# Late layer-norm work of a feed-forward/attention/feed-forward kernel: one piece of VectorE's per slot, by a table

### What does this kernel compute?

```python
x = x + 0.5 * ffn(layernorm(x))
x = x + attn(layernorm(x))
x = x + 0.5 * ffn(layernorm(x))

def attn(x, Q, K, VO):                       # 16 heads, rank 64
    xq = einsum('btd,hrd->bthr', x, Q)
    xk = einsum('bud,hrd->buhr', x, K)
    scores = einsum('bthr,buhr->bthu', xq, xk) / sqrt(128)
    return einsum('bthu,bud,hde->bte', softmax(scores), x, VO)

def ffn(x, ...):                             # 3 blocks, 128 -> 128 -> 128
    for blk in range(3):
        y = qlora_linear(h, ...); y = norm(y, gamma, beta); y = gelu(y)
        h = qlora_linear(y, ...) + h
```

### What does the change do?

1. Offsets become a table: for each batch and each part of its late work, the slots. The two-slot parts (add the feed-forward result, statistics, split of the turned tokens) no longer share a slot of VectorE with another part. Before, counting slots modulo 16, VectorE had split and statistics in slot 5, split and seed in slot 6, and adding and statistics in slot 11.
2. VectorE now ends a norm's moments with the four `bn_aggr`; the `+ eps` and the seed are done by GpSimd, in the first of now six parts of its Newton work. Each part still has at most three operations.
3. GpSimd does `xn_low` of batch 0 before `vo_low`, and no longer waits for the moments of batch 0 ahead of `vo_low`.

```diff
-        def attn_slot(n):
-            return 16 * (n - 1) - 6 if n > 1 else -3
-
-        def ffn_slot(m):
-            return 16 * (m + 1) + 4
...
+        PARTS = 6
+
+        def two(k):
+            return [k, k + 1]
+
+        def attn_slots(n):
+
+            if n == 1:
+                return {"post": two(-3), "stats": two(-2), "means": [-1], "newton": [-1, -1, 0, 0, 1, 1],
+                        "apply": two(4), "halves": two(5), "turn": two(6), "low": two(12)}
+            k = 16 * n - 21
+            return {"post": two(k), "stats": two(k + 2), "means": [k + 4], "newton": list(range(k + 5, k + 11)),
+                    "apply": two(k + 11), "halves": two(k + 13), "turn": two(k + 13), "low": two(k + 17)}
+
+        def ffn_slots(m):
+            k = 16 * (m + 1) + 3
+            return {"stats": two(k), "means": [k + 2], "newton": list(range(k + 3, k + 9)), "apply": two(k + 9),
+                    "turn": two(k + 11)}
...
                 if part == 0:
-                    if seeded(kind, b) > 1:
-                        pool.wait_ge(nrstd_ready, seeded(kind, b) - 1)
-                    pool.wait_ge(nseed_ready, seeded(kind, b))
-                for n in range(3 * part, min(3 * part + 3, 12)):
+                    if nth_mean(kind, b) > 1:
+                        pool.wait_ge(nrstd_ready, nth_mean(kind, b) - 1)
+                    pool.wait_ge(nmean_ready, nth_mean(kind, b))
+                    plink(pool, pool.tensor_scalar(v, mv[:, tiles, 1], 1.0, LN_EPS, ALU.mult, ALU.add))
+                    plink(pool, pool.tensor_scalar(y.bitcast(I32), v.bitcast(I32), -0.5, MAGIC, ALU.mult, ALU.add))
+                for n in range(max(3 * part - 2, 0), min(3 * part + 1, 12)):
...
-            pool.wait_ge(moments_ready, 3)
+            xn_low(0, 0)
+            xn_low(0, 1)
             vo_low(0)
             vo_low(1)
-            xn_low(0, 0)
-            xn_low(0, 1)
...
-            def late_seed(b):
-                tiles = batch_tiles(b)
-                norm_means(tiles)
-                link(dve, nc.vector.tensor_scalar(var[:, tiles], mv[:, tiles, 1], LN_EPS, None, ALU.add))
-                nc.vector.tensor_scalar(rstd[:, tiles].bitcast(I32), var[:, tiles].bitcast(I32), -0.5, MAGIC,
-                                        ALU.mult, ALU.add).then_inc(nseed_ready, 1)
+            def late_means(b):
+                for t in range(b * TT, (b + 1) * TT):
+                    ins = nc.vector.bn_aggr(mv[:, t, :], stats[:, t, :])
+                ins.then_inc(nmean_ready, 1)
```

More of the change, by code:

```diff
@@ L171, in macaron @@
         w_scaled = sem("w_scaled")
-        nseed_ready = sem("nseed_ready")
+        nmean_ready = sem("nmean_ready")
         nrstd_ready = sem("nrstd_ready")
@@ L222, in macaron, with nth_mean, late_at @@
         SLOTS = range(-6, NH + 1)
-        def attn_slot(n):
-            return 16 * (n - 1) - 6 if n > 1 else -3
-        def ffn_slot(m):
-            return 16 * (m + 1) + 4
[L230 to L240, removed]
+        PARTS = 6
[12 more added lines that the diff above has]
+                    "turn": two(k + 11)}
+        AHEAD = {"attn": {n: attn_slots(n) for n in range(1, B)}, "ffn": {m: ffn_slots(m) for m in range(B - 1)}}
+        MEANS = sorted((AHEAD[kind][b]["means"][0], kind, b) for kind in AHEAD for b in AHEAD[kind])
+        def nth_mean(kind, b):
+            return [key[1:] for key in MEANS].index((kind, b)) + 1
+        def late_at(k, kind, what):
+            return [(b, part) for b, slots in AHEAD[kind].items() for part, at_slot in enumerate(slots[what])
+                    if at_slot == k]
         def half_tiles(b, h):
@@ L431, in late_newton @@
                         plink(pool, pool.tensor_tensor(y, y, n_t[:, :], ALU.mult))
-                if part == 4:
+                if part == PARTS - 1:
                     plink(pool, pool.tensor_tensor(n_t[:, :], mv[:, tiles, 0], y, ALU.mult))
@@ L466, in late @@
             def late(k):
[L467 to L474, removed]
+                for kind in ("attn", "ffn"):
+                    for b, part in late_at(k, kind, "newton"):
+                        late_newton(kind, b, part)
+                for n, h in late_at(k, "attn", "low"):
+                    xn_low(n, h)
             def slot(k):
@@ L623, in late @@
             def late(k):
[L624 to L636, removed]
+                for n, h in late_at(k, "attn", "apply"):
+                    act.wait_ge(nrstd_ready, nth_mean("attn", n))
+                    apply_half(n, h, xat_a)
+                for n, h in late_at(k, "attn", "turn"):
+                    halves_turned(n, h, late_ps)
+                for n, h in late_at(k, "attn", "halves"):
+                    halves_tokens(n, h)
+                for m, h in late_at(k, "ffn", "apply"):
+                    act.wait_ge(nrstd_ready, nth_mean("ffn", m))
+                    apply_half(m, h, xff_a)
+                for m, h in late_at(k, "ffn", "turn"):
+                    pre_half(m, h, late_ps)
             def slot(k):
@@ L931, in late @@
             def late(k):
[L932 to L946, removed]
+                for n, h in late_at(k, "attn", "post"):
+                    step_x_half(n, h, late_ps)
+                for n, h in late_at(k, "attn", "stats"):
+                    dve.wait_ge(x1_ready, 2 * n + h + 1)
+                    norm_stats(half_tiles(n, h))
+                for n, part in late_at(k, "attn", "means"):
+                    late_means(n)
+                for n, h in late_at(k, "attn", "turn"):
+                    split(n, h, late_ps)
+                for m, h in late_at(k, "ffn", "stats"):
+                    dve.wait_ge(x_added, HPB * (m + 1))
+                    norm_stats(half_tiles(m, h))
+                for m, part in late_at(k, "ffn", "means"):
+                    late_means(m)
             def slot(k):
@@ L1209, in late @@
             def late(k):
[L1210 to L1218, removed]
+                for n, h in late_at(k, "attn", "post"):
+                    late_turn(k, h_tile(n), h, post_t, x1_ready, 2 * n + h + 1)
+                for n, h in late_at(k, "attn", "turn"):
+                    wait_attn_xhat(pe, n, h)
+                    late_turn(k, x_tile(n), h, xn_t, xsplit_done, 2 * n + h + 1)
+                for m, h in late_at(k, "ffn", "turn"):
+                    pe.wait_ge(xff_a, 2 * m + h + 1)
+                    late_turn(k, x_tile(m), h, pre_t, h0_ready, B + 2 * m + h + 1)
             def slot(k):
```

### Where does the old version spend its time?

The page is one execution under the profiler, slowest core; times in us unless marked ns, Lnnn a source line. Parts: engine busy times, 40 slices in busy tenths (PEclk is TensorE's granted clock), DMA queues, the critical chain, the costliest instruction groups (busy, mean ns, idle before and its releaser), DMA issues.

```text
span 1019.3 us, 19252 instructions
## 1 busy us (share of the span) xinstructions
PE 961.0 (94%) x5892; PEld 499.6 (49%) x5892; DVE 887.4 (87%) x1782; ACT 808.5 (79%) x1343; POOL 826.2 (81%) x912
## 2 busy tenths in 40 slices
PE   4897799999999999999999999999999999999897
PEld 4664244444444444444444444444444444444675
DVE  7678998998999899989998999899989988995566
ACT  4875579878888888888888978897889788878674
POOL 2646389889898999899989998999889988899552
PEclk9998899999999999999999999999999999999999
DMA  9000323233222322222233223222222232321002
GB/s 245 1 2 0 83 60 63 57 64 64 55 60 60 64 62 63 63 63 63 63 63 63 63 62 64 57 63 57 62 58 63 57 66 62 65 57 27 2 1 83
DMA packets 71742, 59.87 MB, mean 59 GB/s; under 512 B 11168, under 2 KB 70560, under 8 KB 71648
## 3 DMA queue, kind: packets, MB, share of 16 engines
q1 hardware_dynamic: 71392, 58.31, 26.4%
q10 hardware_dynamic: 256, 0.39, 0.2%
HBM read 6.23 MB, written 2.10 MB: 8 GB/s over the span
## 4 chain that ended last, share of the span: by engine, by line
PE 71%; DVE 19%; issue 4%; ACT 3%; POOL 2%; DMA 1%; DVEq 0%; SPq 0%; ACTq 0%; POOLq 0%
PE ps L1156 9%; PE ps L1158 9%; PE ps L1157 9%; PE ps L1148 8%; PE ps L1149 8%; PE ps L1141 5%; DVE mcol L900 5%; PE ps L1086 3%; PE ps L1175 3%; PE ps L1133 3%; PE ps L1058 3%; PE ps L1171 2%; PE ps L1172 2%; DVE head_ops L911 2%; PE ps L1135 2%
## 5 line engine op out<-in xcount | busy, mean ns | idle before, releaser
L455 POOL TENSOR_TENSOR p_lo<-work_b,p_hi 128x1024 f16<-128x1024 f32 x256 | 539.8, 2129 | 76.3 <-ACT p_hi L610 74.0
L900 DVE TENSOR_REDUCE mcol<-ps 128x2 f16<-128x1024 f32 x256 | 301.0, 1220 | 0.7 <-PE ps L1141 0.6
L605 ACT ACTIVATE work_b<-ps,exp_scale 128x1024 f32<-128x1024 f32 x256 | 271.6, 1111 | 33.3 <-PE ps L1149 31.9
L610 ACT ACTIVATE p_hi<-work_b 128x1024 f16<-128x1024 f32 x256 | 256.1, 1055 | 0.0
L1148 PE MATMUL ps<-head_ops 128*128 128x512 f16 x512 | 195.0, 381 | 1.1 <-DVE mcol L900 1.1
L1156 PE MATMUL ps<-p_hi,xn_hi 128*128 128x512 f16 x512 | 194.8, 380 | 0.4 <-DVE pair_ops L889 0.4
L1149 PE MATMUL ps<-head_ops 128*128 128x512 f16 x512 | 194.9, 381 | 0.0
L1158 PE MATMUL ps<-p_lo,xn_hi 128*128 128x512 f16 x512 | 194.1, 379 | 0.0
L1157 PE MATMUL ps<-p_hi,xn_lo 128*128 128x512 f16 x512 | 194.1, 379 | 0.0
L464 POOL TENSOR_TENSOR x<-x,o_sb 128x512 f32<-128x512 f32 x128 | 162.7, 1271 | 6.5 <-DVE o_sb L928 2.1
L911 DVE STREAM_TRANSPOSE head_ops<-mcol 32x128 f16<-32x128 f16 x512 | 155.4, 303 | 9.3
(11 more groups left out here) (131 smaller groups left out, 1390.9 us busy)
## 6 DMA issues: line engine op xcount, KB each, us to landing
head_ops<-pair_ops SPq DMA_DIRECT2D x512, 64.0 KB, 2.0
head_ops<-pair_ops SPq DMA_DIRECT2D x128, 128.0 KB, 2.4
x<-x_dram SPq DMA_DIRECT2D x8, 256.0 KB, 6.1
out<-x SPq DMA_DIRECT2D x8, 256.0 KB, 2.6
vo_last<-wvo_dram SPq DMA_DIRECT2D x1, 1024.0 KB, 11.9
qk<-wq_dram SPq DMA_DIRECT2D x1, 512.0 KB, 5.3
qk<-wk_dram SPq DMA_DIRECT2D x1, 512.0 KB, 6.1
scl<-scales_dram ACTq DMA_DIRECT2D x8, 48.0 KB, 5.5
```

The lines of the kernel that those rows point to most:

```text
L455: pool.tensor_tensor(p_lo[:, k % 2, rows, :], p32[:, k % 2, rows, :], p_hi[:, k % 2, rows, :], ALU.subtract).then_inc(plo_done, 1)
L605: nc.scalar.activation(p32[:, k % 2, 2 * a:2 * a + 2, :], s_ps[a], ACT.Exp, scale=exp_scale[:, 0:1]).then_inc(exp_done, 1)
L610: nc.scalar.activation(p_hi[:, k % 2, 2 * a:2 * a + 2, :], p32[:, k % 2, 2 * a:2 * a + 2, :], ACT.Copy).then_inc(phi_done, 1)
L900: nc.vector.tensor_reduce(mcol[:, pair % 2, :, t, 0], s_ps[t % 2], AX.X, ALU.max, negate=True).then_inc(max_red, 1)
```

### How long did it take before?

| what | value |
|---|---|
| time, median of 3 (lowest to highest) | 1020.96 us (1019.09 to 1021.09) |
| the profiled execution's own time, its span | 1021.44 us, 1019.3 us |
| mean granted TensorE clock | 0.988 |
| busy: TensorE matmul | 961.0 us, 94% |
| busy: VectorE | 887.4 us, 87% |
| busy: ScalarE | 808.5 us, 79% |
| busy: GpSimd | 826.2 us, 81% |
| chain that ended last | PE 71%, DVE 19%, issue 4%, ACT 3%, POOL 2%, DMA 1% |

### Did it help?

Change in run time: -1.5%.

The changed kernel took 1005.86 us in the median (1003.13 to 1006.63, four runs) beside 1020.17 us before (four runs): a ratio of 0.985, 95% interval 0.9833 to 0.9868. In a second comparison it took 1004.06 us (1001.07 to 1005.07) beside 1021.43 us, a ratio of 0.9841 (0.9824 to 0.9857). The profiled execution took 1005.08 us, with a span of 1003.3 us against 1019.3 us.

What follows compares the result with a forecast made beforehand. TensorE was taken to set the attention's pace, stalling mainly for VectorE's low half of y. 1021.0 less 13.5, 1.5 and 3.7 was given as about 1002.5 us, range 998 to 1009 us.

Steps and rivals of the forecast that it cites:

- held up by GpSimd: VectorE's add of eps, 1.22 us each for four columns, read as waiting until GpSimd's running subtraction ends.
- two late pieces in consecutive slots: Attention: TensorE's 16 waits, 15.0 us, fall where VectorE has two such pieces in a row or a seed.
- 13.5 us for the waits: Attention: of TensorE's 15.0 us waiting for VectorE's low half of y, 13 to 14 us go.
- 1.5 us for what follows them: Attention: stalls also delay row maxima and later matmuls; perhaps 2 us more, entered in the sum as 1.5.
- 3.7 us at the start: Batch 0's two normalizing operations on VectorE, behind GpSimd's subtractions no longer, fall from 4.18 to about 0.5 us.
- none falls in a slot that was fuller before: GpSimd gains two operations of about 0.2 us per norm, none in an already fuller slot.
- a GpSimd that is late in every slot: Low half of exponentials late 0.3 us in 84 Newton slots, giving back 25 us, ending at 1027; slower given 0.03.

### Why was the prediction right or wrong?

The prediction was 1002.5 us, in a range of 998 to 1009 us; the kernel took 1005.86 us beside 1020.17 us. Direction and range held, but two terms were off in opposite directions, and one reason was wrong. That the time still fell well inside the range is in part luck: the attention gave 3 us more than forecast, and the start gave little or nothing where 3.7 us were counted. (The terms as written, 1021.0 less 13.5, 1.5 and 3.7, add up to 1002.3 us.)

**Main cause.** The gain comes from taking the add of eps and the seed, 14 times, off VectorE, where the add stood still until GpSimd's running subtraction ended: 1.22 us in the mean for four columns. Moving these two operations alone to GpSimd took the kernel from 1020.63 to 1003.39 us (ratio 0.9825), TensorE's waits for the low half of y from 15.0 to 0.8 us, and the attention from 826.7 to 810.1 us. Rewriting them on VectorE with two inputs changed nothing (1020.26 us beside 1021.43 us, the first still 1.21 us), so it is the standing still beside GpSimd and not the one-input form. That they were held up by GpSimd was predicted, and right. The two operations at their unhindered 0.17 us each on VectorE were not run; that they would cost next to nothing is an estimate from the slots in which VectorE does two other late pieces of 0.9 us in all, where TensorE came 0.03 us later at most.

**Wrong: that the stalls also come of two late pieces in consecutive slots.** A slot is one head of one batch, some 6.5 us of the attention, and a late piece is work for another batch done in it. The prediction put TensorE's 16 waits down to two such pieces of VectorE's in consecutive slots or a seed, and counted on slots of their own for the split of the turned tokens and the statistics. The trace before could have told: each of the 14 long waits stands behind an add of eps and a seed, and the other two stayed. The table alone, with the seed left on VectorE, took 1020.7 us beside 1020.63 us, with 15.6 us of waits; and with the seed moved and all pieces still doubled up, no long stall was left. VectorE's slack ahead of the low half of y (0.42 us a slot) absorbs a doubled piece of 0.9 us, but not an add and a seed of 1.2 us and more behind the means. What the table did give is about 1.2 us in the attention (808.9 us against 810.1 us with the seed moved alone), too little to show in the times, and mostly because ScalarE's late pieces no longer share a slot, of which the prediction said nothing.

**Mis-sized: the stalls.** 13.5 us for the waits and 1.5 us for what follows them were counted, 15 us. The attention, from the first output matmul to the last batch's statistics, got shorter by 17.8 us (826.7 to 808.9 us), 16.6 us by the seed and 1.2 us by the table. The waits themselves were sized well: TensorE's idle time there fell by 14.2 us. What was too small is what a stall costs beside its wait: the first low-half matmul came 1.05 to 1.32 us later than usual where the wait is shown as 0.88 to 1.14 us, 16.7 us over the 14 stalls.

**The step that failed: 3.7 us at the start.** Its first half was right: with the value weights' subtractions out of the way, VectorE's two normalizing operations took 0.60 us in place of 4.18 us, and that order alone took the kernel to 1015.33 us beside 1020.63 us, 2.9 us of it in the trace of that stretch. But with the whole change the stretch from there to the first output of the attention was 2.9 us longer than before in one trace (39.7 against 36.8 us) and only 1.0 us shorter in another (35.8 us). The prediction said of GpSimd's added operations that none falls in a slot that was fuller before. For batch 1 that is false: the table puts its means and Newton work two parts to a slot, and the first two ahead of the attention's first subtraction for the exponentials. GpSimd's program waited there for VectorE's means, and TensorE for GpSimd, 3.8 us. Behind it TensorE ran at half clock, which cost another 2.5 us in the first trace. With that one row of the table put back to the slots of before the kernel took 999.53 us beside 1020.63 us (ratio 0.9791), some 5 to 6 us less than the change as made; two traces with the same clock ahead of the wait are 5.3 us apart there. What the diff's table said of batch 1 could be read before the run.

**Not found: a GpSimd that is late in every slot.** This was the strongest way to the other side, at 1027 us. GpSimd's idle time ahead of these subtractions fell from 76.3 to 45.9 us over the run, nearly all of it still waits for ScalarE's high half; TensorE waited for GpSimd once, at the start.

**Left open.** Executions of the changed kernel took 1001.07 to 1006.63 us. Two traces show 4 us of that as the granted clock at the start; what sets it there is not settled. The same goes for the order at the start alone, which gave 5.3 us in the median where its trace accounts for 2.9 us: its two fastest executions had a mean granted clock of 0.998, its profiled one 0.988.

### What carries over to other kernels?

- A tiny operation with a mean of over a microsecond, where the same form takes 0.17 us elsewhere, is waiting and not working: compare its end with the end of what runs on GpSimd at that time. If they agree, move the operation or its neighbour; spreading the work over more slots only changes how long it stands still.
- A wait that is written ahead of the first work of a full pipeline is paid by the whole pipeline. When work goes to another engine's in-order program, look at what stands behind it at the start, not only at the steady slots.
- Undo the parts of a bundled change one by one: here one part gave 16.6 of the 17.8 us in the attention, one gave the start, one row of the third took that back, and the rest of the table gave about 1.2 us in the traces and nothing that the times could resolve.

### What did the runs show of the hardware?

- VectorE's operation of 128x4 elements from and to the on-chip memory took 0.17 us alone and up to 1.65 us, and 2.05 us for batch 1's seed, beside a GpSimd subtraction of 128x1024 (2.1 us), with one input and with two alike. The aggregates and statistics (128x6, 128x128) and what reads TensorE's accumulators, such as the reductions of 1.22 us, ran beside it at their usual length.
- Two late pieces of VectorE's in one slot, without a held operation, delayed TensorE by 0.03 us at most although VectorE is busy 87% of the span: the low half of y usually ends 0.15 us before TensorE starts on the high half, and there it ended 0.07 us after.
- One wait of 3.8 us cost more than itself: the granted clock was 0.50 from 120 to 125 us in one execution and 0.80 in another, and the work from its end to the first output matmul took 8.3 and 7.25 us; it took 6.0 us with batch 1's norm later and no such wait.
